# Cached weight slabs in quarter loads with a k-outer matmul order, and result stores issued from SyncE

## The chip, the cores and the metric

One Trainium2 chip, all 8 cores. Each core works on 2048 of the 16384 rows of x and needs both full weights; the cores do not talk to each other. The metric is the device time of the slowest core in microseconds (us), lower is better. The engines are PE (TensorE, matmuls), DVE (VectorE), ACT (ScalarE), POOL (GpSimd) and SP (SyncE, which here only issues transfers).

## The reference

Two linear layers, each between two layer norms and with a residual (LN is the norm without gain or bias):

```python
elem_mask = repeat(repeat(block_sums(mask, 32, 32) > 0, 32, 0), 32, 1)
w1 = weight1 * elem_mask                  # 4096 x 4096
x = x + LN(einsum('bsk,nk->bsn', LN(x), w1))
w2 = sign(weight2)                        # 4096 x 4096
x = x + LN(einsum('bsi,oi->bso', LN(x), w2) + bias)
```

x is (2, 8192, 4096) in fp32. The kernel multiplies in bf16 with fp32 accumulation.

## The kernel before, in words

It is written in raw Bass: each `@blk.<engine>` block appends to the instruction stream of one engine, in the order of the Python code, and all synchronization is by semaphores. `wt(engine, mark)` waits for one, `inc(ins, name)` raises one. Every stream runs strictly in its own order, so an instruction that waits holds all that stands behind it on its engine.

A core's 2048 rows of x are four chunks c of 512 rows, each of four tiles tt of 128 rows. Per chunk: normalize x and transpose it on PE into HT; layer 0 (`layer == 0`); `emit_a2` forms the new x (XP), normalizes and transposes it into HT; layer 1; and the finalization, which adds norm and residual and stores 128 x 4096 fp32 (2 MB) per tile through the one buffer OS.

A layer is 16 slabs sl of weights, `nsl, kh = sl // 2, sl % 2`: 512 output columns nsl, half kh of the contraction. A slab is 128 x 8192 bf16 (2 MB) in one of two buffers WSL; slab use `su` takes buffer `su % 2`. It feeds 4 x 16 = 64 matmuls of 128 x 512 into the four PSUM banks of pmm, one bank per tile tt; the bank accumulates over both halves. In chunk 0 SP loads fp32 pieces of 0.5 MB (w1s, w2s) to WST, DVE (L375, mask) or ACT (L389, sign) writes them to WSL, and POOL stores each finished slab to c1m or c2m. In chunks 1 to 3 SP loads the finished slab from there in one transfer (L415), as soon as the slab two before it has been multiplied.

`emit_slab_mm` writes PE's part: for each tile, wait for HT and for the copy of the bank (even slabs), then 16 matmuls (L456). Behind the odd slab each bank is copied to ARAW, by ACT in layer 0 of chunks 1 to 3 (L483), by DVE elsewhere (L510 in layer 0, L512 in layer 1), which then takes bn_stats (L493, L519). The copy of bank tt waits for `mm_marks[tt]`, and in the next chunk also for the finalization of tile tt to have read ARAW (`fin_war`, vFi).

The finalization of chunk c stands in layer 0 of chunk c + 1, at `sl == 1`: per tile DVE writes OS (L765, 2.4 us; it waits for the store before it, sO) and adds XP (L768, 4.5 us); POOL waits for vFo and stores OS (L776). The four tiles share OS and so follow one another. At that point of the code the load of slab 2 has been written (`emit_w_load_prep(c, layer, sl + 1)` stands ahead of it in the loop), and that of slab 3 not yet. On POOL the x loads of `emit_a2` (L657) come next. The last chunk's finalization stands alone at the end.

Of the kernel before, what the change touches and what calls it, by code (L numbers as in the profile page):

```python
# [5 lines left out]
try:  # L6
# [17 lines left out]
NT = TC // 128  # L24
NSL = 16
KTS = 16
# [5 lines left out]
SEMS = ["sW0", "sW1", "sWs0", "sWs1", "sX0", "sX1", "sY0", "sY1", "sM", "sM1", "sC0", "sC1",  # L32
        "sB", "sO", "sA",
        "vW", "vW2", "vMM", "vEv", "vSd", "vTr", "vTe", "vNm", "vSt", "vAs",
        "vDs", "vPs", "vMk", "vTp", "vBi", "vFi", "vFo", "vXf"]


def build():
# [16 lines left out]
    with es:  # L55
# [54 lines left out]
        prev_ev = [None]  # L110
# [209 lines left out]
        def emit_w_load_prep(c, layer, sl):  # L320
            su = state["slab_uses"]
            state["slab_uses"] += 1
            buf = WSL[su % 2]
            nsl, kh = sl // 2, sl % 2
            free_marks = []
            if su >= 2:
                free_marks.append(slab_done.get(su - 2))
                free_marks.append(cachew_use.get(su - 2))

            if c == 0:  # L330
                q_load = {}
                L1B = NSL * NQ

                @blk.sync
                def _(s):
                    for q in range(NQ):
                        u = state["wst_uses"]
                        state["wst_uses"] += 1
                        prior = u - 2
                        if prior >= 0:  # L340
                            if prior >= L1B:
                                s.wait_ge(sem["vW2"], prior - L1B + 1)
                            else:
                                s.wait_ge(sem["vW"], prior + 1)
                        sn = "sW%d" % (u % 2)
                        s.dma_start(WST[u % 2][:, :],
                                    (w1s_d if layer == 0 else w2s_d)[
                                        sl, :, q * 1024:(q + 1) * 1024]
                                    ).then_inc(sem[sn], 16)
                        cnt[sn] += 16  # L350
                        q_load[q] = (sn, cnt[sn])
                wfirst = state["wst_uses"] - NQ

                res = {}
                if layer == 0:
                    @blk.vector
                    def _(v):
                        for q in range(NQ):
                            wt(v, q_load[q])
                            if q == 0:  # L360
                                wt(v, bte_ready[nsl])
                                for fm in free_marks:
                                    wt(v, fm)
                            j0 = q * KTQ
                            dst = buf[:, j0 * 512:(j0 + KTQ) * 512].rearrange(
                                "p (j nb i) -> p j nb i", j=KTQ, i=32)
                            src = WST[(wfirst + q) % 2][:, :].rearrange(
                                "p (j nb i) -> p j nb i", j=KTQ, i=32)
                            mk = BTE[nsl % 2][:, (kh * 16 + j0) * 16:
                                              (kh * 16 + j0 + KTQ) * 16  # L370
                                              ].rearrange("p (j nb) -> p j nb",
                                                          j=KTQ
                                              ).unsqueeze(3).broadcast_to(
                                              [128, KTQ, 16, 32])
                            ins = v.tensor_tensor(dst, src, mk, op=OP.mult)  # L375
                            inc(ins, "vW", 1)
                        res["m"] = ("vW", cnt["vW"])
                        if kh == 1:
                            bte_freed[nsl] = ("vW", cnt["vW"])
                else:  # L380
# [24 lines left out]
            else:  # L405
                res = {}

                @blk.sync
                def _(s):
                    for fm in free_marks:  # L410
                        wt(s, fm)
                    if c == 1:
                        wt(s, cachew_data[(layer, sl)])
                    sn = "sWs%d" % (su % 2)
                    s.dma_start(buf[:, :], cm_d[layer][sl, :, :]  # L415
                                ).then_inc(sem[sn], 16)
                    cnt[sn] += 16
                    res["m"] = (sn, cnt[sn])
                ready = res["m"]

            return ready, su

        def acc_bank(use8, nsl, tt):
            return pmm[:, tt * 512:(tt + 1) * 512]

        def emit_slab_mm(c, layer, sl, ready, su, ev_at, ht_mark, site,
# [3 lines left out]

            interleave = pre_tt is not None and c >= 1

            @blk.tensor
            def _(t):
                if pre_tt is not None and not interleave:
                    for tt in range(NT):
                        pre_tt(t, tt)
                if not interleave:
                    wt(t, ready)
                for tt in range(NT):  # L440
                    if interleave:
                        pre_tt(t, tt)
                        if tt == 0:
                            wt(t, ready)
                    if kh == 0:
                        wt(t, ht_mark(tt))
                        prev_use = nsl - 1
                        if prev_use >= 0:
                            wt(t, ev_at.get((prev_use, tt)))
                        elif nsl == 0 and prev_ev[0] is not None:  # L450
                            wt(t, prev_ev[0][tt])
                    for j in range(KTS):
                        st_ap = HT[:, (kh * KTS + j) * 512 + tt * 128:
                                   (kh * KTS + j) * 512 + tt * 128 + 128]
                        mv_ap = WSL[su % 2][:, j * 512:(j + 1) * 512]
                        ins = t.matmul(acc_bank(use8, nsl, tt),  # L456
                                       st_ap, mv_ap,
                                       start=(kh == 0 and j == 0),
                                       stop=(kh == 1 and j == KTS - 1))
                    if kh == 1 and tt < NT - 1:  # L460
                        mm_marks[tt] = inc(ins, "vMM", 1)
                if kh == 1:
                    mm_marks[NT - 1] = inc(ins, "vMM", 1)
                    slab_done[su] = ("vMM", cnt["vMM"])
                else:
                    slab_done[su] = inc(ins, "vSd", 1)
# [284 lines left out]
        def emit_finalize_tile(c, chain3, tt):  # L751
# [18 lines left out]
                                             OP.subtract, OP.add)  # L770
                fin[tt] = inc(ins, "vFo", 1)

            @blk.gpsimd
            def _(g, tt=tt):
                wt(g, fin[tt])
                g.dma_start(out_d[t0 + tt * 128: t0 + (tt + 1) * 128, :],  # L776
                            OS[:, :]).then_inc(sem["sO"], 16)
                cnt["sO"] += 16

# [8 lines left out]
        for c in range(NCH):  # L788
# [11 lines left out]
            for layer in range(2):  # L800
# [17 lines left out]
                def ht_mark(tt, _tb=tr_base):  # L818
                    return ("vTe", _tb + 2 * tt + 2)
# [74 lines left out]
```

## Time and profile before

| | |
|---|---|
| time, two runs | 3372.03 and 3578.65 us, median 3475.34 |
| profiled execution | 3372.74 us, its span 3371.2 us (slowest core) |
| cores, span | 3312.6 to 3371.2 us |
| busy share: PE, DVE, ACT, POOL | 60%, 24%, 18%, 10% |
| moved by DMA | 573 MB, mean 170 GB/s |

The span runs from the first to the last instruction of the slowest core. About 1490 us of it are chunk 0, in which weights are prepared; chunks 1 to 3 take some 600 us each. Busy PE is not PE at its peak, as matmuls are pipelined and PE's clock has two levels.

### The profile page before, as it was taken

To read this page: it belongs to the slowest core of one execution; us is meant where nothing else is said; L and a number is where in the kernel's file an instruction comes from. 1 tells how busy PE (TensorE), PEld (TensorE's weight loads), DVE (VectorE), ACT (ScalarE), POOL (GpSimd) and SP (SyncE) were. 2 spreads that over 40 slices of the span, in tenths; PEclk is the share of its full clock that TensorE was granted. 3 is DMA by queue.
4 is the path that set the end of the run, shared out by engine and by line. 5 is a ranking of instruction groups with operands and counts; after the bars stand their busy time and mean duration, and the time that the engine had idled before them with its cause. 6 is when DMAs were issued, how large, how long until landed. Compare 5 with 4: busy or idle time off the path is not lost.

```text
span 3371.2 us, 24253 instructions; the slowest of 8 cores (3312.6 to 3371.2 us)
## 1 busy us (share of the span) xinstructions
PE 2025.0 (60%) x9272; PEld 932.5 (28%) x9272; DVE 806.6 (24%) x1300; ACT 607.7 (18%) x460; POOL 347.7 (10%) x344
## 2 busy tenths in 40 slices
PE   1033224332623555566895799589579967966991
PEld 0011001110211222223342344334234433423440
DVE  0132122221440101014103222420322142022114
ACT  0120000000045333333113300311330031124000
POOL 4404431344000000000000000000000000000000
PEclk9996566666866777877997899789779978987996
DMA  3465566565744777774544354444334445442332
GB/s 125 128 198 202 190 222 201 183 201 189 235 144 143 219 221 232 226 243 150 199 150 150 100 175 156 163 184 157 140 119 157 174 135 212 153 150 75 150 150 100
DMA packets 72946, 573.14 MB, mean 170 GB/s; under 512 B 8800, under 2 KB 8816, under 8 KB 42112
## 3 DMA queue, kind: packets, MB, share of 16 engines
q1 hardware_dynamic: 51840, 343.96, 30.5%
q0 software_dynamic: 20992, 227.64, 19.4%
q8 instruction: 75, 1.23, 0.2%
q14 instruction: 39, 0.32, 0.0%
HBM read 470.86 MB, written 100.70 MB: 170 GB/s over the span
## 4 chain that ended last, share of the span: by engine, by line
PE 37%; DMA 29%; DVE 11%; ACT 10%; POOL 7%; issue 5%; DVEq 0%; POOLq 0%; ACTq 0%; SPq 0%
PE pmm L456 35%; DMA WST<-w2s 11%; DMA WST<-w1s 8%; POOL MHI L250 7%; DMA OS<-mask 3%; DMA out<-OS 3%; DVE WSL L375 2%; ACT WSL L389 2%; DMA XS<-x 2%; ACT HS L720 2%; ACT HS L689 2%; DVE OS L768 2%; DMA WSL<-c1m 1%; DVE BNST L575 1%; DVE OS L765 1%
## 5 line engine op out<-in xcount | busy, mean ns | idle before, releaser
L456 PE MATMUL pmm<-WSL,HT 128*128 128x512 bf16 x8192 | 1896.0, 396 | 407.4 <-ACT WSL L389 213.8
L456 PEld LDWEIGHTS pmm<-WSL,HT 128*128 128x128 bf16 x8192 | 824.9, 101 | 1468.9 <-issue 585.0
L512 DVE TENSOR_TENSOR ARAW<-pmm,BIASF 128x512 bf16<-128x512 f32 x128 | 88.3, 692 | 912.0 <-PE pmm L456 912.0
L274 PE MATMUL ptB<-COLRED,P4T 128*4 128x512 bf16 x8 | 4.7, 586 | 494.0 <-ACT COLRED L264 494.0
L204 PE MATMUL ptA<-IDN,HS 128*128 128x128 bf16 x576 | 64.7, 302 | 351.7 <-ACT HS L720 233.6
L375 DVE TENSOR_TENSOR WSL<-WST,BTE 128x1024 bf16<-128x1024 f32 x128 | 155.6, 1224 | 206.2 <-DMA WST<-w1s 204.9
L389 ACT ACTIVATE WSL<-WST 128x1024 bf16<-128x1024 f32 x128 | 135.1, 1056 | 268.5 <-DMA WST<-w2s 268.4
L493 DVE BATCH_NORM_STATS2 BNST<-ARAW 128x6 f32<-128x512 bf16 x96 | 59.3, 680 | 502.1 <-ACT ARAW L483 502.1
L204 PEld LDWEIGHTS ptA<-IDN,HS 128*128 128x128 bf16 x576 | 56.6, 139 | 365.0 <-issue 364.3
L264 ACT ACT_TABLE_LOAD x8 | 10.3, 1283 | 739.3 <-POOL MHI L250 739.3
L274 PEld LDWEIGHTS ptB<-COLRED,P4T 128*4 128x4 bf16 x8 | 0.6, 80 | 498.4 <-issue 498.4
L250 POOL TENSOR_TENSOR MHI<-MHI 128x1024 int32<-128x1024 int32 (+3 forms) x128 | 125.9, 984 | 18.3
L214 ACT ACTIVATE HT<-ptA 128x2048 bf16<-128x2048 bf16 x36 | 67.6, 1877 | 274.7 <-PE ptA L204 274.7
L575 DVE BATCH_NORM_STATS2 BNST<-XS 128x6 f32<-128x512 f32 x128 | 78.4, 680 | 147.0 <-DMA XS<-x 147.0
L288 DVE TENSOR_SCALAR BRT<-ptB 4x512 bf16<-4x512 f32 x8 | 5.4, 679 | 432.0 <-PE ptB L274 432.0
L483 ACT ACTIVATE ARAW<-pmm 128x512 bf16<-128x512 f32 x96 | 57.3, 597 | 260.3 <-PE pmm L456 153.1
L519 DVE BATCH_NORM_STATS2 BNST<-ARAW 128x6 f32<-128x512 bf16 x160 | 98.9, 681 | 4.1
L483 ACT ACT_TABLE_LOAD x24 | 30.8, 1283 | 361.7 <-PE pmm L456 361.7
L657 POOL DMA_DIRECT2D XS<-x x32 | 18.5, 579 | 748.1 <-DVE XP L682 553.7
L544 POOL DMA_DIRECT2D XS<-x x24 | 12.7, 529 | 613.9 <-ACT HS L609 564.5
L768 DVE SCALAR_TENSOR_TENSOR OS<-XP,AUX,OS 128x4096 f32<-128x4096 bf16 x16 | 71.8, 4485 | 1.7
L250 POOL TENSOR_TENSOR MHI<-OS 128x2048 int32<-128x2048 int32 x16 | 57.6, 3599 | 108.0 <-DMA OS<-mask 107.8
(59 smaller groups left out, 815.6 us busy)
## 6 DMA issues: line engine op xcount, KB each, us to landing
WSL<-c1m SPq DMA_DIRECT2D x48, 2048.0 KB, 9.4
WSL<-c2m SPq DMA_DIRECT2D x48, 2048.0 KB, 8.8
WST<-w1s SPq DMA_DIRECT2D x128, 512.0 KB, 4.8
WST<-w2s SPq DMA_DIRECT2D x128, 512.0 KB, 4.5
XS<-x POOLq DMA_DIRECT2D x56, 1024.0 KB, 6.2
OS<-mask POOLq DMA_DIRECT2D x16, 2048.0 KB, 10.3
XP<-mask POOLq DMA_DIRECT2D x16, 2048.0 KB, 12.6
c1m<-WSL POOLq DMA_DIRECT2D x16, 2048.0 KB, 10.0
```

Of the source, the lines that this page charges most:

```text
L204: ins = t.transpose(pt[:, j * 128:(j + 1) * 128], HS[:, ktg * 128:(ktg + 1) * 128], IDN[:, :])
L214: ins = eng.activation(dst, src, AF.Identity)
L250: ins = g.tensor_tensor(MHI[:, dst_off:dst_off + dst_n], a[:, :, 0], a[:, :, 1], op=OP.add)
L375: ins = v.tensor_tensor(dst, src, mk, op=OP.mult)
L389: ins = s.activation(buf[:, j0 * 512:(j0 + KTQ) * 512], WST[(wfirst + q) % 2][:, :], AF.Sign)
L456: ins = t.matmul(acc_bank(use8, nsl, tt), st_ap, mv_ap, start=(kh == 0 and j == 0), stop=(kh == 1 and j == KTS - 1))
L483: ins = s.activation(dst, acc_bank(use8, nsl, tt), AF.Identity)
L512: ins = v.tensor_tensor(dst, acc_bank(use8, nsl, tt), BIASF[:, nsl * 512:(nsl + 1) * 512], op=OP.add)
L519: ins = v.bn_stats(BNST[:, sslot * 48 + nsl * 6: sslot * 48 + (nsl + 1) * 6], ARAW[:, tt * D + nsl * 512: tt * D + (nsl + 1) * 512])
L575: ins = v.bn_stats(bn[:, (hf * 4 + q) * 6: (hf * 4 + q + 1) * 6], xb[:, q * 512:(q + 1) * 512])
L689: ins = s.activation(HS[:, :], XP[:, tt * D:(tt + 1) * D], AF.Square, accum_out=XSQ[:, tt:tt + 1])
L768: ins = v.scalar_tensor_tensor(OS[:, :], XP[:, tt * D:(tt + 1) * D], mrs3, OS[:, :], OP.subtract, OP.add)
```

## The change

It has three parts. The load of a cached slab becomes four loads of 2048 columns (4 of its 16 k-tiles each), each with its own semaphore, sQ0_0 to sQ1_3. From slab 4 on in chunks 1 to 3, PE runs k-tiles outside and tiles inside: before k-tiles 0, 4, 8 and 12 it waits for their quarter, and each group of four matmuls goes through the four banks; the waits for HT and for all four bank copies stand ahead of the slab's first matmul. Slabs 0 to 3 keep the old order and wait for all four quarters at the start. The stores of the finalization move from POOL to SP. Chunk 0 keeps its loads and its order.

```diff
             else:
-                res = {}
+                qmarks = []
                 @blk.sync
...
-                    sn = "sWs%d" % (su % 2)
-                    s.dma_start(buf[:, :], cm_d[layer][sl, :, :]
-                                ).then_inc(sem[sn], 16)
+                    for q in range(4):
+                        sn = "sQ%d_%d" % (su % 2, q)
+                        s.dma_start(buf[:, q * 2048:(q + 1) * 2048],
+                                    cm_d[layer][sl, :, q * 2048:(q + 1) * 2048]
+                                    ).then_inc(sem[sn], 16)
+                        cnt[sn] += 16
+                        qmarks.append((sn, cnt[sn]))
+                ready = qmarks
...
+                if isinstance(ready, list) and pre_tt is None and sl >= 4:
+                    for tt in range(NT):
+                        if kh == 0:
+                            wt(t, ht_mark(tt))
+                            prev_use = nsl - 1
+                            if prev_use >= 0:
+                                wt(t, ev_at.get((prev_use, tt)))
...
                     for j in range(KTS):
+                        if j % 4 == 0:
+                            wt(t, ready[j // 4])
+                        for tt in range(NT):
...
+                            ins = t.matmul(acc_bank(use8, nsl, tt),
+                                           st_ap, mv_ap,
+                                           start=(kh == 0 and j == 0),
+                                           stop=(kh == 1 and j == KTS - 1))
+                            if kh == 1 and j == KTS - 1:
+                                mm_marks[tt] = inc(ins, "vMM", 1)
+                else:
...
-            @blk.gpsimd
-            def _(g, tt=tt):
-                wt(g, fin[tt])
-                g.dma_start(out_d[t0 + tt * 128: t0 + (tt + 1) * 128, :],
+            @blk.sync
+            def _(s, tt=tt):
+                wt(s, fin[tt])
+                s.dma_start(out_d[t0 + tt * 128: t0 + (tt + 1) * 128, :],
                             OS[:, :]).then_inc(sem["sO"], 16)
```

PE before, chunk 1, layer 0: slab 3 (from the wait for sWs1) and slab 4. vEv counts bank copies, vTe the evacuated transposes, sWs0 and sWs1 the slab loads.

```order
L456 MATMUL pmm<-WSL,HT 128x512 [waits sWs1]
L456 MATMUL pmm<-WSL,HT 128x512 x63
L433 UNCONDITIONAL_BRANCH
L456 MATMUL pmm<-WSL,HT 128x512 [waits sWs0,vTe,vEv]
L456 MATMUL pmm<-WSL,HT 128x512 x15
L456 MATMUL pmm<-WSL,HT 128x512 [waits vTe,vEv]
L456 MATMUL pmm<-WSL,HT 128x512 x15
L456 MATMUL pmm<-WSL,HT 128x512 [waits vTe,vEv]
L456 MATMUL pmm<-WSL,HT 128x512 x15
L456 MATMUL pmm<-WSL,HT 128x512 [waits vTe,vEv]
L456 MATMUL pmm<-WSL,HT 128x512 x15
```

Slab 3 waits for its load alone; slab 4 asks for one bank copy ahead of each 16 matmuls. PE after, the same place, and the start of slab 5:

```order
L492 MATMUL pmm<-WSL,HT 128x512 [waits sQ1_0,sQ1_1,sQ1_2,sQ1_3]
L492 MATMUL pmm<-WSL,HT 128x512 x63
L443 UNCONDITIONAL_BRANCH
L469 MATMUL pmm<-WSL,HT 128x512 [waits vTe,vEv,sQ0_0]
L469 MATMUL pmm<-WSL,HT 128x512 x15
L469 MATMUL pmm<-WSL,HT 128x512 [waits sQ0_1]
L469 MATMUL pmm<-WSL,HT 128x512 x15
L469 MATMUL pmm<-WSL,HT 128x512 [waits sQ0_2]
L469 MATMUL pmm<-WSL,HT 128x512 x15
L469 MATMUL pmm<-WSL,HT 128x512 [waits sQ0_3]
L469 MATMUL pmm<-WSL,HT 128x512 x15
L443 UNCONDITIONAL_BRANCH
L469 MATMUL pmm<-WSL,HT 128x512 [waits sQ1_0]
L469 MATMUL pmm<-WSL,HT 128x512 x15
L469 MATMUL pmm<-WSL,HT 128x512 [waits sQ1_1]
```

Slab 3 waits for its four quarters at once. In slab 4 the waits for copies (vEv) all stand at the first matmul, and three waits for quarters have come in between.

SP before, chunk 1, layer 0: the loads of slabs 0 to 4 (vSd and vMM: a slab has been multiplied; sC: its cached copy has been stored).

```order
L415 DMA WSL0<-c1m 128x8192 [waits vSd,sC0]
L408 UNCONDITIONAL_BRANCH
L415 DMA WSL1<-c1m 128x8192 [waits vMM,sC1]
L408 UNCONDITIONAL_BRANCH
L415 DMA WSL0<-c1m 128x8192 [waits vSd,sC0]
L408 UNCONDITIONAL_BRANCH
L415 DMA WSL1<-c1m 128x8192 [waits vMM,sC1]
L408 UNCONDITIONAL_BRANCH
L415 DMA WSL0<-c1m 128x8192 [waits vSd,sC0]
```

The loads follow each other with nothing in between. SP after, from slab 2's load to the first quarter of slab 3's (vFo: OS of a tile is complete):

```order
L417 DMA WSL0<-c1m 128x2048 [waits vSd,sC0]
L417 DMA WSL0<-c1m 128x2048 x3
L810 UNCONDITIONAL_BRANCH
L813 DMA out<-OS 128x4096 [waits vFo]
L810 UNCONDITIONAL_BRANCH
L813 DMA out<-OS 128x4096 [waits vFo]
L810 UNCONDITIONAL_BRANCH
L813 DMA out<-OS 128x4096 [waits vFo]
L810 UNCONDITIONAL_BRANCH
L813 DMA out<-OS 128x4096 [waits vFo]
L409 UNCONDITIONAL_BRANCH
L417 DMA WSL1<-c1m 128x2048 [waits vMM,sC1]
```

The four stores stand between slab 2's load and slab 3's; on POOL, nothing stands in their place.

## Rows read from the trace of the kernel before

**Rows 1.** The page's first lines: span, and part 1, busy time.
```profile
span 3371.2 us, 24253 instructions; the slowest of 8 cores (3312.6 to 3371.2 us)
...
PE 2025.0 (60%) x9272; PEld 932.5 (28%) x9272; DVE 806.6 (24%) x1300; ACT 607.7 (18%) x460; POOL 347.7 (10%) x344
```

**Rows 2.** The chain of waits, in order of time: start us, us, what.
```profile
1565.77 9.25 DMA out<-OS
...
1617.15 15.30 DMA WSL<-c1m
1632.80 165.93 PE pmm L456 x768
...
1891.53 212.51 PE pmm L456 x976
...
3318.05 6.57 DMA out<-OS
```

**Rows 3.** The waits: engine line waited for, us in total, times, longest us.
```profile
DVE OS L765 <- DMA out<-OS: 111.9, 12, 14.3
...
PE pmm L456 <- ACT ARAW L483: 49.3, 6, 9.7
...
PE pmm L456 <- DMA WSL<-c1m: 6.7, 3, 2.6
```

**Rows 4.** The timeline of ACT, chunk 1, layer 0; in brackets idle before, releaser.
```profile
1677.93 1.28 ACT L483 ACT_TABLE_LOAD   x1 [16.65 <-PE pmm L456]
...
1681.40 0.60 ACT L483 ACTIVATE ARAW<-pmm 128x512 bf16<-128x512 f32 x1 [1.58 <-PE pmm L456]
...
1798.81 0.60 ACT L483 ACTIVATE ARAW<-pmm 128x512 bf16<-128x512 f32 x1 [2.86 <-PE pmm L456]
```

**Rows 5.** The timeline of DVE at the end of the last layer.
```profile
3302.32 0.69 DVE L512 TENSOR_TENSOR ARAW<-pmm,BIASF 128x512 bf16<-128x512 f32 x1 [2.76 <-PE pmm L456]
```

**Rows 6.** The view of line L456.
```profile
L456 PE MATMUL pmm<-WSL,HT x8192: 376/379/634, 220.2 to 3301.8; 128*128 128x512 bf16 x200
```

**Rows 7.** The timeline of all engines around the finalization in chunk 1.
```profile
1560.69 4.48 DVE L768 SCALAR_TENSOR_TENSOR OS<-XP,AUX,OS 128x4096 f32<-128x4096 bf16 x1
...
1564.14 26.08 PE L456 MATMUL pmm<-WSL,HT 128*128 128x512 bf16 x112 [2.29 <-ACT HT L214]
...
1575.11 2.35 DVE L765 TENSOR_SCALAR OS<-ARAW,RS 128x4096 f32<-128x4096 bf16 x1 [9.93 <-DMA out<-OS]
...
1596.22 0.60 ACT L483 ACTIVATE ARAW<-pmm 128x512 bf16<-128x512 f32 x1 [18.01 <-DVE OS L765]
...
1596.96 6.01 PE L456 MATMUL pmm<-WSL,HT 128*128 128x512 bf16 x16 [6.74 <-ACT ARAW L483]
...
1616.17 1.06 POOL L657 DMA_DIRECT2D XS<-x  x2
```

**Rows 8.** The timeline of PE, three groups after short pauses.
```profile
1528.67 3.61 PE L456 MATMUL pmm<-WSL,HT 128*128 128x512 bf16 x16 [2.29 <-ACT HT L214]
...
1545.98 5.30 PE L456 MATMUL pmm<-WSL,HT 128*128 128x512 bf16 x16 [2.29 <-ACT HT L214]
...
1632.80 7.50 PE L456 MATMUL pmm<-WSL,HT 128*128 128x512 bf16 x34 [1.97 <-DMA WSL<-c1m]
```

**Rows 9.** The DMA view: issues, KB each, median us to landing.
```profile
WSL<-c1m SPq DMA_DIRECT2D x48, 2048.0 KB, 9.4
...
WST<-w2s SPq DMA_DIRECT2D x128, 512.0 KB, 4.5
XS<-x POOLq DMA_DIRECT2D x56, 1024.0 KB, 6.2
...
XS<-x SPq DMA_DIRECT2D x8, 1024.0 KB, 7.0
```

**Rows 10.** Windows: busy us of PE, PEld, DVE, ACT, POOL, then PEclk, DMA share, GB/s.
```profile
1545.98:1551.28 5.30, 5.30 (x16) 1.89 (x16) 4.12 (x8) 0.00 (x0) 0.00 (x0) 0.68 0.23 73
...
1640.00:1700.00 60.00, 60.00 (x280) 27.20 (x279) 4.94 (x8) 7.34 (x10) 0.00 (x0) 1.00 0.42 140
```

More of the change, by code:

```diff
@@ L34 @@
         "vW", "vW2", "vMM", "vEv", "vSd", "vTr", "vTe", "vNm", "vSt", "vAs",
-        "vDs", "vPs", "vMk", "vTp", "vBi", "vFi", "vFo", "vXf"]
+        "vDs", "vPs", "vMk", "vTp", "vBi", "vFi", "vFo", "vXf",
+        "sQ0_0", "sQ0_1", "sQ0_2", "sQ0_3", "sQ1_0", "sQ1_1", "sQ1_2", "sQ1_3"]
 def build():
@@ L413, in _ @@
                         wt(s, cachew_data[(layer, sl)])
-                    sn = "sWs%d" % (su % 2)
-                    s.dma_start(buf[:, :], cm_d[layer][sl, :, :]
-                                ).then_inc(sem[sn], 16)
-                    cnt[sn] += 16
-                    res["m"] = (sn, cnt[sn])
-                ready = res["m"]
+                    for q in range(4):
[6 more added lines that the diff above has]
+                ready = qmarks
             return ready, su
@@ L431, in emit_slab_mm, with wt_ready @@
             interleave = pre_tt is not None and c >= 1
+            def wt_ready(t):
+                if isinstance(ready, list):
+                    for m in ready:
+                        wt(t, m)
+                else:
+                    wt(t, ready)
             @blk.tensor
@@ L438, in _ @@
                 if not interleave:
[L439 to L451, printed above, removed]
-                    for j in range(KTS):
[L453 to L461, printed above, removed]
@@ new lines, in _ @@
+                    if not (isinstance(ready, list) and pre_tt is None
+                            and sl >= 4):
+                        wt_ready(t)
+                ins = None
+                if isinstance(ready, list) and pre_tt is None and sl >= 4:
[5 more added lines that the diff above has]
+                                wt(t, ev_at.get((prev_use, tt)))
+                            elif nsl == 0 and prev_ev[0] is not None:
+                                wt(t, prev_ev[0][tt])
+                    for j in range(KTS):
+                        if j % 4 == 0:
+                            wt(t, ready[j // 4])
+                        for tt in range(NT):
+                            st_ap = HT[:, (kh * KTS + j) * 512 + tt * 128:
+                                       (kh * KTS + j) * 512 + tt * 128 + 128]
+                            mv_ap = WSL[su % 2][:, j * 512:(j + 1) * 512]
+                            ins = t.matmul(acc_bank(use8, nsl, tt),
[4 more added lines that the diff above has]
+                                mm_marks[tt] = inc(ins, "vMM", 1)
+                else:
+                    for tt in range(NT):
+                        if interleave:
+                            pre_tt(t, tt)
+                            if tt == 0:
+                                wt_ready(t)
+                        if kh == 0:
+                            wt(t, ht_mark(tt))
+                            prev_use = nsl - 1
+                            if prev_use >= 0:
+                                wt(t, ev_at.get((prev_use, tt)))
+                            elif nsl == 0 and prev_ev[0] is not None:
+                                wt(t, prev_ev[0][tt])
+                        for j in range(KTS):
+                            st_ap = HT[:, (kh * KTS + j) * 512 + tt * 128:
+                                       (kh * KTS + j) * 512 + tt * 128 + 128]
+                            mv_ap = WSL[su % 2][:, j * 512:(j + 1) * 512]
+                            ins = t.matmul(acc_bank(use8, nsl, tt),
+                                           st_ap, mv_ap,
+                                           start=(kh == 0 and j == 0),
+                                           stop=(kh == 1 and j == KTS - 1))
+                        if kh == 1 and tt < NT - 1:
+                            mm_marks[tt] = inc(ins, "vMM", 1)
+                    if kh == 1:
+                        mm_marks[NT - 1] = inc(ins, "vMM", 1)
@@ L462, in _ @@
                 if kh == 1:
-                    mm_marks[NT - 1] = inc(ins, "vMM", 1)
                     slab_done[su] = ("vMM", cnt["vMM"])
```

## The prediction

> **What bounds the kernel now.** The page's first lines: the eight cores take 3312.6 to 3371.2 us, and TensorE (PE) is busy 60% of the slowest one's span [rows 1]; a share of the span hides where it is pressed, so the next view is the chain of work that ended last, in order of time [rows 2]. There the last three chunks (rows of x 512 to 2047, some 600 us each) show long unbroken pieces of matmuls: 768 in 165.93 us, that is 0.216 us each, and 976 in 212.51. In these pieces nothing but PE's own rate counts: whatever makes PE wait there is paid in full. The chain's other large pieces in a chunk are the stores of the previous chunk's result, 9.25 us for the first, and one slab load of 15.30 us. The waits say the same from the other side [rows 3]: PE waits for a cached slab load only 3 times in the whole run, 6.7 us in all, so what finer loads can win is at most those 6.7; DVE waits 111.9 us, 12 times, for a store to release OS, which is three waits in each of four finalizations.
>
> The sum is made against the profiled execution, 3372.7 us (span 3371.2 and 1.5 around it). The two runs shown stand at 3372.0 and 3578.7, so their median, 3475.3, is some 103 above my base; I forecast a time comparable with 3372.
>
> **Part 1: the new matmul order, no cover for the evictions.** Before, PE finishes bank 0 of the four PSUM banks after 16 of a slab's 64 matmuls, and ACT (layer 0) or DVE (layer 1) copies it out while PE works on the next bank. Only the last bank's copy comes after the slab, and the next slab first needs bank 0. That is why the long pieces of [rows 2] have no gap. After, in slabs 4 to 15 of each cached layer, the four banks are completed by the last four matmuls, within 0.65 us, and the next even slab waits for all four copies before its first matmul. Nothing hides that: PE is in order, and its next work is that slab.
>
> Layer 0, the pause: [rows 4] are of ACT's row. Each group starts with a table load of 1.28, which begins when bank 0 is complete, then come copies of 0.60. The last copy of the layer starts at 1798.81, 0.1 us after the modelled end of the last matmul (1632.80 + 165.93 = 1798.73, [rows 2]). Counted from the end of the slab's last matmul: bank 0 is complete at -0.65, the table load runs from -0.55 to 0.73, four copies of 0.60 end at 3.13, and PE resumes 0.14 after a copy (copy of 1596.22 + 0.60, matmul at 1596.96 [rows 7]): 3.27. Matmuls follow each other 0.16 before the modelled end of the one before (a matmul's 0.379 [rows 6] against 0.216), so 3.4 us are lost per pause. Layer 1, DVE without a table load [rows 5]: -0.55 + 4 x 0.69 + 0.14 + 0.16 = 2.5. Full pauses stand between slabs 5/6, 7/8, 9/10, 11/12 and 13/14: five a layer, three cached chunks. That is 15 x 3.4 = 51 and 15 x 2.5 = 38. Between slabs 3 and 4 the old order still makes the banks, so only the fourth copy is waited for, about 1.0; in layer 0 PE idles 1.97 there already, for the load [rows 8]; together 0. How closely copies follow each other isn't shown for waits that are already met; 10% either way, 80 to 98 for the two terms.
>
> The end of each layer: the last copy and the bn_stats behind it stand on the chain to the next normalization. After, it ends at 3.13 where it ended 0.70 (layer 0), and at 2.2 where it ended 0.8 (layer 1): 3 x 2.4 + 3 x 1.4 = 12.
>
> **Part 2: the clock.** Dense work runs at a granted clock of 1.00, the level of 2.4 GHz [rows 10]. [Rows 8] have two groups of 16 matmuls after the same pause of 2.29, each behind 32 small transposes: one took 3.61 us, the full rate, the other 5.30, 1.7 more, at a mean granted clock of 0.68, so part of it at 1.2 GHz [rows 10]; after a pause of 1.97 within dense work 34 matmuls took 7.50, full rate [rows 8]. After 6.74 of waiting 16 took 6.01, which is 2.4 more [rows 7]. So each of the 30 new pauses costs between 0 and 2.4. I take 1.5 for the longer ones of layer 0 and 0.9 for those of layer 1, nearer to the two equal pauses than to the long one: 15 x 1.5 + 15 x 0.9 = 36; ends 0 and 72.
>
> The Trainium skill (TensorE: Matmul & The Clock Gate, HAM oscillation) describes a kernel that falls back to the half rate at every recurring wait and pays the warm-up each time. By that rule all 30 pauses would pay the 1.7, 51 in place of 36; the trace agrees only in part, since of two equal pauses one paid.
>
> **Part 3: the stores in SP's row.** SP now runs slab 2's load, four stores, slab 3's load; each store waits for vFo, and slab 3's load stands behind the fourth. Before, POOL held the stores, and slab 3's load was in flight as soon as slab 1 was done. Step by step in chunk 1 (times of before in [rows 7]): OS of tile 0 is complete at 1565.2, but SP is still waiting to issue slab 2's load, which needs slab 0 (whose last 16 matmuls start at 1564.14 and take some 5). The store is issued at about 1571, behind 2 MB of load. A slab load takes 9.4 in the median, a store alone 6.57 [rows 2, 9]; two transfers on one queue overlap in part, so I set the landing at 1584, where DVE resumed at 1575.11. Tiles 1 to 3 then each take 2.35 + 4.49 on DVE and 6.6 to land: tile 1 stored at 1591, landed 1598; tile 2 stored at 1605, landed 1611.5; tile 3 frees ARAW at 1614 and is stored at 1619. Slab 3's load is issued at 1619 to 1620.5, behind that store, and lands near 1632.5. Slab 2's last bank is multiplied from about 1614.7 to 1620, so PE stands still for 12 us, and slab 3 starts at 1632.5 where before it started at 1617.0: 15.5 later. What is hidden: slab 4's load, issued when slab 2 is done, lands before slab 3 ends. Three chunks: 46. Bounds: 5 a chunk, if store and load share the engines as in the 15.30 us of [rows 2] and the first store isn't held; 30, if each of the transfers takes a load's 13 to 15 us: 15 to 90.
>
> POOL in turn issues the two x loads of the second normalization, which stood behind the fourth store (1616.17, [rows 7]), as soon as XS is free; DVE needs them only at the layer's end, so nothing is gained but a calmer queue at slab 4. In the tail only three landings are waited for, 6.57 each; x loads of 1 MB took 7.0 on SP and 6.2 on POOL [rows 9], POOL issues 0.5 after DVE: 0, within 3.
>
> The Trainium skill (DMA: Bandwidth & Descriptors, Issuing engines are not separate DMA queues) says that transfers from all issuing engines run on the same DMA engines and that the issuer only changes issue time. By it alone this part would cost nothing and the sum be 46 lower. It speaks of rates, and a load that stands behind a semaphore wait in an in-order row isn't a matter of rate.
>
> **Part 4: quarter loads.** Four issues instead of one, hidden behind 13.8 us of matmuls a slab. A quarter of 0.5 MB is the size of the WST loads, 4.5 to land [rows 9]: one after the other 18, overlapped no longer than the 9.4 of the whole. From slab 4 on even 18 would be hidden, as quarter q is needed 3.45 x q after the start; slabs 1 to 3 could wait up to 4 each, 6 layers: 0 to 50. I take 0, since the loads are queued together. A change of bank at every matmul: 48 changes lie in the 768 matmuls at 0.216, with no trace of a price; 0 taken, and some 9 us if each of 4608 cost 2 ns.
>
> Sum: 51 + 38 + 0 + 12 + 36 + 46 = 183. 3372.7 + 183 = 3556. Ends: 80 + 12 + 0 + 15 = 107, 3480; above, 98 + 12 + 72 + 90 + 50 would be 3695, but not all at once.
>
> **Rivals.** A, the pauses alone: PE keeps its clock and the stores cost 5 a chunk: 3372.7 + 89 + 12 + 15 = 3489. For it: full rate after 1.97 of waiting. Against: 3.4 is longer, and slab 3's place in SP's row. B, everything dear: 2.4 a pause, 25 us a chunk for the stores: 3372.7 + 101 + 72 + 75 = 3621; quarter loads that come late would look alike. C, other side, not slower: the stores pace the layer starts. If a store from SP lands in 6.6 even beside loads, the nine landings of chunks 1 to 3 (9.25 the first) give back about 3 each, 27, and the load waits of 6.7 go. That decides only if the pauses stay under 1 us each (30 x 1 = 30), which needs copies of banks 0 to 2 to run beside matmuls: 3372.7 + 30 - 34 = 3369. Against it: all four semaphores are raised by the last four matmuls, and the table load alone is 1.28. D, that it doesn't do what it says: the early start on a first quarter brings nothing, as the loads are there already; this is part of the forecast.
>
> **How the numbers follow.** Forecast 0.62, A 0.15, B 0.20, C 0.03. The range takes A and B in: 3475 to 3670. Faster or slower by 2% (67 us) is about what a measurement of this kernel tells from no change. Over 2% slower starts at 3440, below A: 0.95; within 2%: 0.04; faster: 0.01.
>
> **What would show it.** Right: in every cached layer five gaps of about 3.4 (ACT) or 2.5 (DVE) in PE's row, PE's waits for the copies (L520, and L549 in layer 1) up from 49 to some 130; four copies in a row behind the last matmul; the granted clock below 1.00 in places within the dense pieces; PE waiting about 12 us for c1m before slab 3, three times; DVE's wait for the first store up by 9. Wrong: slab 3 on time, or a store from SP landing much faster or slower than 6.6; gaps under 1; a wait for quarter loads inside slabs.

## The result and the profile after

| | before | after |
|---|---|---|
| median | 3376.98 us (10 runs) | 3536.99 us (11 runs) |
| ratio | 1 | 1.050, 95% interval 1.0472 to 1.0527 |
| profiled execution, slowest core's span | 3371.2 | 3527.6 |
| cores, span | 3312.6 to 3371.2 | 3481.8 to 3527.6 |

The changed kernel is slower by 5.0%, 160 us by the medians; 3556 had been forecast. Some executions of a kernel are disturbed (the cores of a die at a lower clock, some per cent longer), 3482.61 and 3578.65 among the ten of the kernel before, whose other eight have the median 3374.1; the ratios and the single times below leave such executions out. In the experiments each ratio compares with runs of the kernel before on the same chip.

The first lines of the page of the changed kernel, the counterpart of [rows 1]:

```profile
span 3527.6 us, 24829 instructions; the slowest of 8 cores (3481.8 to 3527.6 us)
...
PE 2061.9 (58%) x9272; PEld 937.3 (27%) x9272; DVE 801.3 (23%) x1300; ACT 601.7 (17%) x460; POOL 343.1 (10%) x328
```

PE's busy share is nearly that of before, and would tell nothing. The chain of waits, in order of time (start us, us, what), shows the stretch that in [rows 2] was one piece of 768 matmuls:

```profile
1646.52 27.80 PE pmm L469 x128
1677.35 29.49 PE pmm L469 x128
1709.86 30.68 PE pmm L469 x128
1743.57 29.20 PE pmm L469 x128
...
1978.69 27.80 PE pmm L469 x128
2008.67 29.49 PE pmm L469 x128
2040.35 27.80 PE pmm L469 x128
```

Each piece is now one pair of slabs, 128 matmuls, and nothing joins them. A piece takes 27.80 us at full rate, 29.49 with one stretch at the lower clock, 30.68 with a longer one. Between the end of one piece and the start of the next lie 3.03 us in layer 0 (1646.52 + 27.80 = 1674.32, next 1677.35) and 2.18 in layer 1 (1978.69 + 27.80 = 2006.49, next 2008.67). A pause costs some 0.17 more than that, by the overlap of two matmuls: taken between starts, 3.21 in the mean of layer 0 and 2.36 in layer 1. The 15 pauses of a layer are alike to within 0.1, on all six cores whose matmul records are complete. What fills one, in the timelines of ACT (layer 0) and DVE (layer 1), whose copies of before are in [rows 4, 5]:

```profile
1706.25 1.28 ACT L520 ACT_TABLE_LOAD   x1 [29.16 <-PE pmm L469]
1707.55 2.06 ACT L520 ACTIVATE ARAW<-pmm 128x512 bf16<-128x512 f32 x4
```

```profile
2037.61 2.48 DVE L549 TENSOR_TENSOR ARAW<-pmm,BIASF 128x512 bf16<-128x512 f32 x4 [26.61 <-PE pmm L469]
```

The table load and then four copies in a row, where before there was one copy every 3.45 us. Four copies take 2.06 on ACT and 2.48 on DVE, less than four times the 0.60 and 0.69 of a single one, since they overlap by a little: on ACT each takes 0.60 and they start 0.48 to 0.49 apart, on DVE each takes 0.68 to 0.69 and they start 0.60 to 0.61 apart. PE resumes 0.25 after the last copy in both (1707.55 + 2.06 = 1709.61, next matmul 1709.86). The windows of three of the pieces or more (columns as in [rows 10]):

```profile
1677.35:1706.65 29.30, 29.30 (x128) 12.79 (x128) 2.32 (x4) 0.40 (x1) 0.00 (x0) 0.94 0.42 137
1709.86:1740.36 30.50, 30.50 (x128) 13.09 (x128) 2.33 (x4) 0.40 (x1) 0.00 (x0) 0.90 0.40 136
...
1646.50:1836.00 189.50, 174.27 (x768) 76.48 (x768) 14.70 (x24) 17.20 (x26) 0.00 (x0) 0.95 0.41 133
```

The granted clock is 0.94 over a piece of 29.49 and 0.90 over one of 30.68; over the whole dense stretch of this layer it is 0.95, where [rows 10] had 1.00. The waits (us in total, times, longest), the counterpart of [rows 3]:

```profile
DVE OS L802 <- DMA out<-OS: 119.4, 12, 20.4
...
PE pmm L469 <- ACT ARAW L520: 48.5, 18, 3.0
...
PE pmm L492 <- DMA WSL<-c1m: 36.4, 3, 12.4
...
PE pmm L469 <- DVE ARAW L549: 36.1, 18, 2.2
```

PE's 36 waits of the new order for copies and three for slab 3's load stand there; a wait of PE for a quarter inside slabs 4 to 15 (L469) does not occur. The chain around the finalization in chunk 1, for [rows 7]:

```profile
1565.87 12.41 DMA out<-OS
...
1585.40 9.15 DMA out<-OS
...
1601.66 6.30 DMA out<-OS
...
1615.56 0.33 SPq L417
...
1615.93 0.93 SPq L417
...
1616.91 1.29 SPq L417
...
1618.23 11.11 DMA WSL<-c1m
...
1629.48 16.10 PE pmm L492 x64
```

Store 0 lands 12.41 after its issue where it took 9.25; store 2 takes 6.30. Store 0 was also held: DVE was done with OS at 1559.36, but SP stood at the wait for slab 2's load, issued that load at 1563.91 and the store at 1565.87, 6.5 later. DVE, which then waits for OS, shows both:

```profile
1578.38 2.35 DVE L802 TENSOR_SCALAR OS<-ARAW,RS 128x4096 f32<-128x4096 bf16 x1 [19.02 <-DMA out<-OS]
...
1629.48 16.09 PE L492 MATMUL pmm<-WSL,HT 128*128 128x512 bf16 x64 [11.90 <-DMA WSL<-c1m]
```

It waits 19.02 where it waited 9.93 in [rows 7]. At 1615.56, half a microsecond behind store 3, SP begins to issue the four quarters of slab 3's load, the last one is out at 1618.23 and lands 11.11 later, and only then does slab 3 start. In the tail a landing takes 6.33, for 6.57 in [rows 2]:

```profile
3480.75 6.33 DMA out<-OS
```

Where the 160 us are can be added up by stage. The table is worked out from the starts of the matmuls in each trace, as a mean over the six cores whose matmul records are complete. "Head" is the time from a layer's beginning to the first matmul of slab 4, "dense" is slabs 4 to 15, each summed over the three cached chunks; the tail is what follows the last matmul.

| us | chunk 0 | heads, layer 0 | dense, layer 0 | heads, layer 1 | dense, layer 1 | tail | sum |
|---|---|---|---|---|---|---|---|
| before | 1487 | 371 | 498 | 419 | 497 | 69 | 3341 |
| after | 1485 | 431 | 558 | 428 | 544 | 64 | 3510 |
| difference | -2 | +61 | +60 | +9 | +47 | -6 | +169 |

### The profile page after: what moved, and what is told of

It reads as the page before. It is cut to its first block, busy times and chain, and to the rows that moved or that the text cites. A ratio compares the mean times of both kernels' runs of the same rounds, so it can differ in the third digit from the quotient of the medians.

```text
span 3527.6 us, 24829 instructions; the slowest of 8 cores (3481.8 to 3527.6 us)
## 1 busy us (share of the span) xinstructions
PE 2061.9 (58%) x9272; PEld 937.3 (27%) x9272; DVE 801.3 (23%) x1300; ACT 601.7 (17%) x460; POOL 343.1 (10%) x328
## 4 chain that ended last, share of the span: by engine, by line
PE 37%; DMA 28%; DVE 11%; ACT 11%; POOL 7%; issue 5%; SPq 0%; DVEq 0%; POOLq 0%; ACTq 0%
PE pmm L469 29%; DMA WST<-w2s 10%; DMA WST<-w1s 8%; PE pmm L492 7%; POOL MHI L251 6%; DMA OS<-mask 4%; DMA out<-OS 3%; DVE WSL L376 2%; ACT WSL L390 2%; DMA XS<-x 2%; ACT HS L757 2%; ACT HS L726 2%; DVE OS L805 2%; ACT HT L215 1%; DVE BNST L612 1%
## 5 line engine op out<-in xcount | busy, mean ns | idle before, releaser
L492 PE MATMUL pmm<-WSL,HT 128*128 128x512 bf16 x3584 | 907.4, 420 | 436.1 <-ACT WSL L390 201.5
L469 PE MATMUL pmm<-WSL,HT 128*128 128x512 bf16 x4608 | 1024.8, 385 | 84.6 <-ACT ARAW L520 48.5
L469 PEld LDWEIGHTS pmm<-WSL,HT 128*128 128x128 bf16 x4608 | 454.1, 99 | 655.3 <-issue 134.3
L549 DVE TENSOR_TENSOR ARAW<-pmm,BIASF 128x512 bf16<-128x512 f32 x128 | 83.2, 687 | 958.7 <-PE pmm L492 513.7
```

The source lines that it names most:

```text
L469: ins = t.matmul(acc_bank(use8, nsl, tt), st_ap, mv_ap, start=(kh == 0 and j == 0), stop=(kh == 1 and j == KTS - 1))
L492: ins = t.matmul(acc_bank(use8, nsl, tt), st_ap, mv_ap, start=(kh == 0 and j == 0), stop=(kh == 1 and j == KTS - 1))
L549: ins = v.tensor_tensor(dst, acc_bank(use8, nsl, tt), BIASF[:, nsl * 512:(nsl + 1) * 512], op=OP.add)
```

## The experiments

Twelve kernels ran. Their rows of the same table, for all but one (slab 3's load ahead of the stores); they come from different chips, and chunk 0, in which no experiment changes the matmuls or the loads, scatters from 1478 to 1489:

| us | chunk 0 | heads 0 | dense 0 | heads 1 | dense 1 | tail | ratio to before (interval) |
|---|---|---|---|---|---|---|---|
| stores only | 1479 | 419 | 497 | 418 | 497 | 63 | 1.0100 (1.0065 to 1.0134) |
| order only | 1481 | 369 | 560 | 429 | 543 | 71 | 1.0389 (1.0357 to 1.0421) |
| old order | 1486 | 425 | 497 | 419 | 498 | 63 | 1.0163 (1.0135 to 1.0191) |
| stores on POOL | 1478 | 366 | 555 | 429 | 541 | 71 | none; two times, 3472.5 and 3478.1 |
| one load | 1487 | 428 | 558 | 429 | 543 | 64 | 1.0546 (1.0495 to 1.0597) |
| pairs of banks | 1486 | 425 | 497 | 420 | 497 | 63 | 1.0134 (1.0047 to 1.0221) |
| copies on DVE | 1482 | 431 | 547 | 427 | 550 | 64 | 1.0459 (1.0371 to 1.0547) |
| filler | 1489 | 432 | 545 | 427 | 532 | 64 | 1.0404 (1.0289 to 1.0520) |
| placed stores | 1486 | 353 | 497 | 418 | 497 | 63 | 0.9894 (0.9876 to 0.9912) |
| half stores | 1484 | 341 | 497 | 418 | 497 | 53 | 0.9850 (0.9832 to 0.9868) |
| quarter stores | 1488 | 342 | 497 | 418 | 497 | 52 | 0.9791 (0.9766 to 0.9816) |

**The stores alone** (before, one part of the change):

```diff
-            @blk.gpsimd
-            def _(g, tt=tt):
+            @blk.sync
+            def _(s, tt=tt):
```

> The kernel before with nothing changed but the stores on SP. Theory: the store term alone, heads of layer 0 from about 123 to 140 and a tail shorter by 3 to 5: 3377 + 45 to 55 = 3427, ratio 1.015, and equal to the first run of this set within 8 us, as they differ only by the quarter loads. Rival (a store's own landing, not its place in the row, makes the cost): DVE's waits for stores grow, but slab 3 isn't late.

Measured: 3393.35 and 3392.70, against 3360.9 of before on that chip, ratio 1.0100: 32 us, where 45 to 55 had been expected. The chain and one of the waits:

```profile
1604.71 11.75 DMA WSL<-c1m
1616.59 181.34 PE pmm L456 x832
```

```profile
PE pmm L456 <- DMA WSL<-c1m: 29.9, 3, 10.4
```

Slab 3's load, issued after store 3, is on the chain with 11.75 us where [rows 2] had slab 4's with 15.30, and PE waits for it three times, 29.9 us, where it waited 6.7. The 832 matmuls behind it run in one piece, slab 4 included: the dense stretch is untouched. The heads are 48 us longer, 16 a chunk, and the tail 7 shorter. So slab 3's load, late behind the stores, is the cost, and it is partly paid back at the end. The run was also expected within 8 us of the one with the order undone, which differs from it by the quarter loads alone, and came out 21 under it; more on this at the quarter loads.

**The order alone** (before, with one load and POOL's stores):

> The kernel before with nothing but the new matmul order (one load per slab, stores on POOL). Theory: dense stretches 184 in layer 0 and 181 in layer 1 for 165.5, heads of layer 1 some 3 us longer for the copies behind the last matmul, heads of layer 0 and tail as before: 3 x 18.5 + 3 x 15.5 + 9 = 111 us over before, ratio 1.033. Together with the stores alone, 1.010, and 1.05 for both. Rival (order and quarter loads help each other): more than 125 us over before.

```profile
PE pmm L468 <- ACT ARAW L519: 46.6, 16, 3.0
...
PE pmm L468 <- DVE ARAW L548: 36.1, 18, 2.2
```

Ratio 1.0389, 127 us by medians (3479.9 against 3353.0). By the stages it is 62 and 46 in the dense stretches, 10 in the heads of layer 1 and nothing in those of layer 0 or the tail: 118, where 111 had been expected. The spans of all cores in all runs on that chip say nearly the same: their mean is 3453.6 us in these six runs and 3331.1 in the eleven of before, 122 apart, so the slowest core loses only some 5 us more than the mean one. The bound set for the rival (125) was passed by the time, but nothing shows the mechanism it named: the dense stretches and the heads of layer 1 are those of the changed kernel to within 2 us, with one load a slab here and quarters there. Order times stores is 1.0389 x 1.0100 = 1.0493; the kernel with both and one load a slab (below) measured 1.0546, and the whole change 1.050.

**The order undone, the rest kept** (the new branch's condition made false):

> The changed kernel with the old matmul order in slabs 4 to 15 (tile outside, k-tile inside, copies waited for bank by bank); quarter loads and stores on SP stay. Theory (the order costs pauses and clock, the stores the rest): the dense stretches go back from about 185 to 165.5 us per layer, some 111 us, the layer ends give back 7 to 10: 3537 - 120 = 3417, ratio to before 1.012. Rival (the quarter loads, with their many more packets, slow the dense stretches): the dense stretches stay above 170 and the time above 3450.

Measured 3412 to 3416 us, 3417 expected. The dense stretches are back at 165.5 to 165.9 a layer, with quarter loads in use. The rival falls.

**The stores undone, the rest kept**:

> The changed kernel with the stores back on POOL; new order and quarter loads stay. Theory (slab 3's load stands behind the fourth store in SP's row): PE's wait of 12 us ahead of slab 3 goes in each chunk, the head of layer 0 (to the first matmul of slab 4) falls from 144 to about 127: 3537 - 50 = 3487, ratio 1.033. Rival (slab 3 is late because quarter loads land late): the 12 us stay, 3530 to 3540.

Measured 3472.5 and 3478.1, two times alone, so without an interval; 3487 expected. PE's wait for a slab load is gone from the waits, and the heads of layer 0 are at 366, where the changed kernel has 431. Slab 3 was late because of the stores, not because it came in quarters.

**The quarter loads undone, the rest kept**:

```diff
-                    for q in range(4):
-                        sn = "sQ%d_%d" % (su % 2, q)
-                        s.dma_start(buf[:, q * 2048:(q + 1) * 2048],
...
+                    sn = "sQ%d_0" % (su % 2)
+                    s.dma_start(buf[:, :], cm_d[layer][sl, :, :]
+                                ).then_inc(sem[sn], 16)
```

> The changed kernel with one load of 2 MB per slab in place of four quarters; new order and stores on SP stay. Theory (quarter loads do nothing): 3527 to 3547, ratio 1.047 to 1.053. Rival A (quarters cost transfer time at slab 3, where the load is waited for): 5 to 15 us less. Rival B (the start on a first quarter helps somewhere): 5 us or more longer.

Ratio 1.0546 with an interval that overlaps that of the changed kernel.

```profile
PE pmm L491 <- DMA WSL<-c1m: 33.7, 3, 12.5
```

PE waits 33.7 for slab 3's load, for 36.4 with quarters; heads of layer 0 are 3 us shorter, all else is equal. Beside the stores alone, the kernel with old order and quarters has heads 6 us longer. So quarters cost 1 to 2 us at each slab 3 (PE waits there 12.3 in the mean of the changed kernel and 11.0 with one load; SP's four issues started between 1615.56 and 1618.23) and give nothing back. In the times this is not resolved. This pair says that quarters win 0.4%. The pair of old orders says that they cost 0.6%: 3392.7 and 3393.4 with one load, 3412 to 3416 with quarters, on one chip, of which the heads show only 6 us. A third pair, with POOL's stores and the new order, says -12 us (115 over before with quarters, 127 without, on two chips). What the 21 us between the old orders are beyond the 6 stays open.

**Pairs of banks**: banks 0 and 1 through all k-tiles, then 2 and 3.

```diff
-                    for j in range(KTS):
-                        if j % 4 == 0:
+                    for pr in range(2):
+                        tts = (2 * pr, 2 * pr + 1)
...
+                        for j in range(KTS):
+                            if j % 4 == 0 and pr == 0:
                                 wt(t, ready[j // 4])
-                        for tt in range(NT):
+                            for tt in tts:
```

> The changed kernel, but slabs 4 to 15 run banks 0 and 1 through all 16 k-tiles and then banks 2 and 3: still a change of bank at every matmul, but two banks are copied while the other two are multiplied. Theory (the cost is the uncovered copies): no pause of 3.42 or 2.58 is left, a dense stretch takes 165 to 167 us, the time equals that of the old order with quarter loads and SP stores (about 3417). Rival (a change of bank at each matmul costs by itself): dense stretches stay above 170.

```profile
1648.20 165.77 PE pmm L467 x768
...
1954.81 165.77 PE pmm L467 x768
```

768 matmuls in 165.77 us, in one piece, with a change of bank at every matmul and k-tiles in the same quarter order. That is as fast as [rows 2] (165.93). It shows both halves at once: a change of bank at every matmul costs nothing, and the pause goes as soon as two banks can be copied beside work. The time, 3411 to 3426, is that of the old order, 3412 to 3416.

**Copies on DVE in layer 0**:

> The changed kernel with DVE instead of ACT copying the banks in layer 0 of chunks 1 to 3. Theory (the pause is table load plus four copies): the 15 gaps of 3.42 become 2.58 like those of layer 1, 12.6 us, layer ends 2.5, and some clock, 3 to 5: 3537 - 19 = 3518. Rival (the pause is set by PE's own waits, not by the copying engine): gaps stay 3.42.

```profile
PE pmm L469 <- DVE ARAW L547: 35.9, 18, 2.2
PE pmm L469 <- DVE ARAW L549: 35.7, 18, 2.2
```

Layer 0's pauses (L547) are now those of layer 1 (L549), about 2.2 a wait, and its dense stretches fall from 558 to 547: 12.6 had been expected for the pauses, 11 found. The time fell by less than forecast, 3531 for 3518. Layer 1's dense stretches were 6 us longer in this profile with nothing changed there; two of the six cores have pieces up to 5.5 us over 27.8, where the other profiles in the table have at most 3.0. The cause wasn't tested.

**Filler in the pause**: PE does 10 matmuls that nobody reads while it waits for the copies. This kernel computes the same result, with 300 matmuls of no use.

```diff
+                    if kh == 0 and sl >= 6:
+                        for _k in range(10):
+                            t.matmul(ptA[:, 0:512], HT[:, 0:128],
+                                     HT[:, 0:512], start=True, stop=True)
```

> The changed kernel with 10 extra matmuls of 128x512 into an unused PSUM tile (their result is read by nobody) ahead of slabs 6, 8, 10, 12 and 14, so that PE works 2.2 of the 2.4 to 3.2 us in which it waits for copies. Theory (the pauses themselves lower the clock): no matmul of the dense stretches at 427 ns any more, dense stretches 165.5 + 16.0 = 181.5 and 165.5 + 11.9 = 177.4, together 28 us less: 3509. Rival (the clock falls for another reason, or the filler delays the slab): no gain, or a longer time.

```profile
1654.36 27.80 PE pmm L473 x128
1685.19 27.80 PE pmm L473 x128
...
1979.03 27.79 PE pmm L473 x128
2009.01 27.79 PE pmm L473 x128
```

Every piece takes 27.80 (or 27.79), and the distance from one to the next is 30.83 in layer 0 and 29.98 in layer 1: 27.62 of matmuls and 3.21 or 2.36 of pause. By the starts of matmuls the dense stretches take 181.6 and 177.3 on each of the six cores, in all three chunks; 181.5 and 177.4 had been expected. The sum, 544.7 and 532.0, is under the changed kernel's 557.8 and 543.6 by 13.1 and 11.7. That is the price of the lower clock, 25 us of the mean core, without any other wait in it. The two times, 3505 and 3515, stand for the expected 3509; their ratio, 1.0404 (1.0289 to 1.052), has an interval that reaches that of the changed kernel, so the gain is shown by the stages and not by the times.

**Slab 3's load ahead of stores 1 to 3 in SP's row**:

> The changed kernel with another order in SP's row: slab 2's load, store 0, slab 3's load, stores 1 to 3, slab 4's load. Theory (place in the row): PE's wait of 12 us ahead of slab 3 goes, three times; store 0 still goes behind slab 2's load, and stores 1 and slab 3's load share the engines: 25 to 38 us less than the changed kernel, 3499 to 3512. Rival (stores on SP cost by transfer, not by place): within 8 us of 3537.

Three times of 3472 to 3499, ratio 1.0345 (1.0247 to 1.0443), 1.5% under the changed kernel's 1.050 (forecast was 0.7 to 1.1%), with a wide interval. Its profile is of another execution than these three and isn't used, so that slab 3 came in time here is not shown.

**Placed stores.** If place in the row is all, then stores on SP that stand where they come due should cost nothing. In the kernel before:

```diff
+                    if head and sl == 1:
+                        emit_store(c - 1, 0, og0)
                     if sl + 1 < NSL:
                         nxt = emit_w_load_prep(c, layer, sl + 1)
+                    if head and sl == 1:
+                        emit_store(c - 1, 1, og0 + 1)
+                    if head and sl == 2:
+                        emit_store(c - 1, 2, og0 + 2)
+                        emit_store(c - 1, 3, og0 + 3)
```

> The kernel before (old order, one load per slab) with the stores on SP, placed in SP's row in the order in which they come due: store 0 ahead of slab 2's load, store 1 behind it, stores 2 and 3 behind slab 3's load. Theory (a store on SP costs by its place alone): heads of layer 0 at the 121 to 125 us of before or up to 5 below, the tail 6 us shorter: 5 to 20 us under before, ratio 0.994 to 0.999. Rival (stores on SP's queue hold the loads there wherever they stand): heads near 130 or more, ratio above 1.005.

The chain around the finalization in chunk 1:

```profile
1553.13 9.75 DMA out<-OS
...
1569.99 8.94 DMA out<-OS
...
1586.04 7.36 DMA out<-OS
...
1596.74 9.15 PE pmm L456 x28
```

Better than forecast: 3333 against 3368, 35 us, where 5 to 20 had been expected. PE waits for no slab load ahead of slab 3 in any chunk, and DVE waits 95.3 us for stores where it waited 111.9. No slab load is left on the chain of this stretch. The same stores, on the same engine's queue, cost 1.0% in one place and gain 1.1% in another.

**Halves and quarters of the store**: DVE writes OS in pieces, each with its own semaphore, and the store of one runs while DVE writes the next. In the kernel before, POOL's stores:

```diff
+                for p in range(2):
+                    if my_og > 0:
+                        v.wait_ge(sem[OSEM[p]], 16 * my_og)
...
+                for p in range(2):
+                    wt(g, fin[(tt, p)])
+                    g.dma_start(out_d[t0 + tt * 128: t0 + (tt + 1) * 128,
+                                      p * 2048:(p + 1) * 2048],
```

> The kernel before, with OS written and stored in two halves of 2048 columns, each with its own semaphore, on POOL. If the chain is DVE, landing, DVE, landing, then DVE can write one half while the other is stored: a tile takes some 8.3 us instead of 14.2. Theory: tail 69 to 51, heads of layer 0 from 123 to about 108: 18 + 3 x 15 = 63 us under before, ratio 0.981. Rival (PE's start in the head is set by the loads, not by the copies that wait for the finalization): only the tail's 18 us, ratio 0.995.

> As the run with halves, in four quarters of 1024 columns: the landing is hidden wholly, 7 to 7.5 us a tile, tail 69 to 48; heads as with halves or 3 us shorter. Theory: 66 to 78 us under before, ratio 0.977 to 0.980. Rival (16 small stores a finalization cost POOL's issue of 0.5 us each and contend with the loads): no better than halves, or worse.

DVE's waits for stores, halves and then quarters, for 111.9 in [rows 3]:

```profile
DVE OS L769 <- DMA out<-OS: 49.9, 14, 8.0
```

```profile
DVE OS L769 <- DMA out<-OS: 33.0, 12, 6.3
```

Both beat both kernels. Halves: 3320.7 against 3368.1, ratio 0.985, less than the 63 us forecast, since a head fell by 10 us and not by 15. Quarters: 3297.9, ratio 0.979. The forecast for quarters (66 to 78 us) held with 70, but not through the step it named: heads and tail are as with halves (342 and 52, 341 and 53). The table can't show what makes quarters faster, as it is of the longest of their five executions (3318.5, for 3313.9 in the profile of halves). By the spans of all cores in all runs quarters are 10 us under halves in the mean core (3284.0, 3294.1) and 23 in the medians of the slowest; why stays open.

## Why the prediction was right

The direction, the size and most terms held: 183 us forecast, 160 measured by the medians and 169 by the mean core's stages. Some of the closeness is luck: the clock was forecast 11 us too high, the pauses 5 and the tail 6, while the fourth copies ahead of slab 4 (7 us over both layers) and the quarter loads (3 to 6) were put at nothing. Term by term:

- **The bound** ("whatever makes PE wait there is paid in full"): held. Every pause appears in full in the dense stretches; with filler they are 165.5 plus five pauses to within 0.1 us.
- **The pauses**, 51 + 38 = 89 forecast: 15 x 3.21 + 15 x 2.36 = 84. The working took four times a single copy, 2.40 and 2.76; in a row they take 2.06 and 2.48, which the prediction had named as not shown by the trace. Against that PE resumes 0.25 after the last copy, for the 0.14 taken.
- **The clock**, 36 forecast: 25, from the filler run. Mis-sized, inside its bounds of 0 and 72. The pieces of 27.80, 29.49 and 30.68 show why: pauses of the same length and kind are followed by none, one or a longer stretch at the lower clock, so the price per pause is a mean, 0.9 in layer 0 and 0.8 in layer 1, where 1.5 and 0.9 had been taken. On the six cores 46 of 90 pauses in layer 0 and 42 of 90 in layer 1 are followed by such a stretch. Had every pause paid the 1.7 of [rows 8], it would have been 51. The Trainium skill (TensorE: Matmul & The Clock Gate, HAM oscillation) describes a kernel in which every recurring wait is paid, one whose waits are longer than the work between them. The trace agrees that recurring pauses bring the clock down, and differs in how often: here 2.4 to 3.2 us stand between 27.6 of work, and half of them are paid.
- **The ends of layers**, 12 forecast: heads of layer 1 are 9.4 longer, 7 forecast of them. But 3.7 of the 9.4 are not the ends: ahead of slab 4 PE now waits for the fourth copy, 1.22 in each layer 1, which the prediction had seen ("about 1.0") and then put at "together 0" for both layers, with a reason for layer 0 alone. So the ends of layer 0 cost 5.7, as the copies in a row are shorter. Of layer 1's ends, 3 x 1.4, the last one can be read in the tail: 63.9 against 62.6 with the stores alone.
- **The fourth copy in layer 0** was covered by PE's 1.97 for slab 4's load only as long as slab 3 came in time. With the stores on SP and the old order that wait is 0, and with the new order PE waits 1.11 a chunk for the copy; 3.3 for this and 2.8 for the two ends of layer 1 make 6 of the us by which the new order lengthens the heads of layer 0 there: 9 with one load (428 against 419), 7 with quarters (431 against 425). With POOL's stores it does not lengthen them (369 against 371). So the order and the stores are not quite independent.
- **The stores**, 46 forecast: 48 in the heads, by the stores alone. Store 0 was to be held 5.8 behind slab 2's load (1565.2 to 1571) and to land at 1584, 19 after OS was complete; it was held 6.5, and DVE waited 19.02. PE's wait ahead of slab 3 was forecast at 12 us and is 11.90 in the timeline. What failed is a side step: "0, within 3" for the tail. It became 6 us shorter: in the trace of before each store is issued 0.57 behind DVE's end, in that of after 0.07, and lands 0.24 sooner, 3 us over four tiles; and where the last store went out from POOL, the span ran on for 4 us past its landing (issued 3360.58, landing 6.57, end 3371.2; a DRAIN of POOL, begun at 3360.56, ends there only at 3370.94), while after, it ends with it (DVE done at 3520.93, landing 6.3, end 3527.6). The first store of each finalization in chunks 1 to 3 took 12.41 to 13.67 on the chain, for the 13 forecast in chunk 1 (1571 to 1584). The price is not one of the transfers themselves: stores on SP cost 32 us or gain 35 by their place in an in-order row. The Trainium skill (DMA: Bandwidth & Descriptors, Issuing engines are not separate DMA queues) states that transfers run on the same DMA engines whichever engine starts them. The landings in the tail, 6.57 from POOL and 6.3 from SP, fit that; it does not bear on what stands behind a store in its issuer's row.
- **The quarter loads**, 0 forecast: 1 to 2 us a chunk, at slab 3 alone; in the times they are not resolved. The bank changes, 0 forecast: 0, by the pairs of banks.

The rivals: A (3489) had the clock at 0, which was 25, and the stores at 5 us a chunk, which were 16; B (3621) had 2.4 a pause for the clock, which was 0.8, and 25 a chunk; C needed pauses under 1 us, and the pairs of banks show what would have been needed for it: copies beside matmuls. D was right as a statement: early quarters win nothing, as loads were there already.

## What to carry to other kernels

An order in which all accumulators finish together moves their whole copy time into the open: keep at least two groups that finish apart, and the finer order is free. A store put into an engine's in-order row holds every load behind it until its data is ready; place it by when it comes due, and look at what stands next in that row. Before buying earlier starts with smaller loads, read how long anything waits for the load, here 6.7 us in 3371; the wait for the stores, 111.9, was worth more.

## What was not expected

- Equal pauses have unequal prices. After a pause of 3.2 us the next 128 matmuls took 27.80, 29.49 or 30.68 us, and with PE kept busy for 2.2 of those 3.2 us always 27.80. Doing work for nobody in a pause won 25 us of the mean core's stages.
- Four copies in a row on ACT took 2.06 us, where one takes 0.60 by itself; DVE's took 2.48 against 0.69.
- SP's issues became slower one after the other at slab 3's load, right behind a store: 0.33, 0.93, 1.29 and 1.31 us for the four quarters, where most loads of the dense stretches show 0.32, 0.43 and 0.43 for the first three. Whether the store does it wasn't tested.
